# Latent attention: probabilities turned by TensorE instead of a second score product, row sums taken with the exponentials, and the first weights loaded a stage earlier

## What was changed

The product `turned`, the small product `top`, and the DMA that writes the maxima go away. `natural` uses three banks in place of two and runs over batches innermost; ScalarE takes the exponential straight from its result, with the maximum as bias and the row sum as a second output; four transposes on TensorE (`turn`) turn each tile of probabilities, and ScalarE and VectorE copy the results from PSUM in turns. `mix` multiplies in blocks of 128 columns, and in place of the product with ones it spreads the reciprocals of the row sums with a product by the identity. Four of the weight loads of stage D (`qbn`, `kvbK`, `owT`, `kvbV`) go to another place in the arena and are issued when stage E starts, not when it has ended.

```diff
...
             NH, QK, ROPE, R, QR, QT6 = 16, 96, 64, 32, 682, 6
+            NATURAL = (0, 1, 7)
             sD_w = sem("D_weights")
...
             sD_nr = sem("D_maxima")
-            sD_tp = sem("D_maxima_turned_psum")
-            sD_tc = sem("D_maxima_turned")
-            sD_mx = [sem("D_maxima_in_even_rows"), sem("D_maxima_in_odd_rows")]
-            sD_st = sem("D_turned_scores")
+            sD_tr = sem("D_probabilities_turned_psum")
+            sD_ta = sem("D_probabilities_turned_by_scalar")
+            sD_tv = sem("D_probabilities_turned_by_vector")
+            sD_rv = sem("D_reciprocal_sums")
+            sD_rc = sem("D_reciprocal_sums_spread")
             sD_ex = sem("D_exponentials")
...
             QBT = ar(QT6, NH * QK)
+            qa = ar(QT6, D)
+            at[0] = 14500
             qbn = ar(NH // 2, QT6 * P)
             kvbK = ar(NH // 2, R)
-            qa = ar(QT6, D)
             owT = ar(NH, D)
...
             C_ = ar(NT, R)
-            nbd, nbT_d = ar(2, 4), ar(2, P)
+            nbd, smd, rvd = ar(16), ar(16), ar(8)
+            Pn, rvb = ar(3, 512), ar(2, 4, 32)
             recd = ar(512)
...
 
-            GS = 16 * NH + 41
+            GS = 16 * NH + 27
 
             def D_sync(sp, si, inst):
+                if si:
+                    sp.wait_ge(s_x, NT * (si - 1))
+                sp.wait_ge(sD_s, 64)
+                sp.dma_start(qbn, d["D_qbn"]).then_inc(sD_s, 16)
+                sp.dma_start(kvbK, d["D_kvbK"]).then_inc(sD_s, 16)
+                sp.dma_start(owT, d["D_ow"].rearrange("(h p) e -> p h e", p=P)).then_inc(sD_s, 16)
+                sp.dma_start(kvbV, d["D_kvbV"]).then_inc(sD_s, 16)
                 if si:
...
                                  d["D_qbp"][j * P:(j + 1) * P, :, :]).then_inc(sD_w, 16)
-                sp.dma_start(qbn, d["D_qbn"]).then_inc(sD_w, 16)
-                sp.dma_start(kvbK, d["D_kvbK"]).then_inc(sD_w, 16)
                 sp.dma_start(qa, d["D_qa"].rearrange("(j p) e -> p j e", p=P)).then_inc(sD_w, 16)
-                sp.dma_start(owT, d["D_ow"].rearrange("(h p) e -> p h e", p=P)).then_inc(sD_w, 16)
-                sp.dma_start(kvbV, d["D_kvbV"]).then_inc(sD_w, 16)
                 sp.wait_ge(sD_pv, AT_VEC["folded"] + 6)
...
                 sp.dma_start(qa2, d["D_qaT"].rearrange("(k p) e -> p k e", p=P)).then_inc(sD_w, 16)
-                sp.dma_start(KTd[QK:QK + 1, :], d["ones"][0:B, :].rearrange("b x -> (b x)").unsqueeze(0)).then_inc(sD_w, 16)
-                for u in range(4 * NH):
-                    h, b = u // 4, u % 4
-                    sp.wait_ge(sD_tc, u + 1)
-                    if u >= 2:
-                        sp.wait_ge(sD_mx[u % 2], 16 * (u // 2))
-                    sp.dma_start(QTd[QK:QK + 1, h % 3, b * L:(b + 1) * L], nbT_d[0:4, u % 2, :]).then_inc(sD_mx[u % 2], 16)
 
...
                 mm = nc.tensor.matmul
-                pe.wait_ge(sD_w, 176)
+                if si:
+                    pe.wait_ge(s_x, NT * si)
+                pe.wait_ge(sD_s, 128)
 
...
                 pe.wait_ge(sD_pv, AT_VEC["rows"] + QT6)
+                pe.wait_ge(sD_w, 112)
                 for f in range(6):
...
                 transpose_tensor(pe, NRM[si], XN)
-                pe.wait_ge(sD_s, 64)
                 pe.wait_ge(sD_pv, AT_VEC["folded"] + 6)
...
                     last.then_inc(sD_kp, 1)
-                pe.wait_ge(sD_w, 240)
+                pe.wait_ge(sD_w, 160)
                 for T in range(NT):
...
                 def natural(u):
-                    h, b, t = u // 16, u // 4 % 4, u % 4
+                    h, t, b = u // 16, u // 4 % 4, u % 4
                     if t == 0:
                         pe.wait_ge(sD_qr, 4 * h + b + 1)
+                    if u >= 3:
+                        pe.wait_ge(sD_ex, u - 2)
+                    mm(bank[NATURAL[u % 3]][:, :], QTd[0:QK, h % 3, b * L + t * P:b * L + (t + 1) * P], KTd[0:QK, b * L:(b + 1) * L],
+                       start=True, stop=True).then_inc(sD_nat, 1)
+
+                def turn(u):
+                    pe.wait_ge(sD_ex, u + 1)
                     if u >= 2:
-                        pe.wait_ge(sD_nr, u - 1)
-                    mm(bank[u % 2][:, :], QTd[0:QK, h % 3, b * L + t * P:b * L + (t + 1) * P], KTd[0:QK, b * L:(b + 1) * L],
-                       start=True, stop=True).then_inc(sD_nat, 1)
-
-                def top(v):
-                    pe.wait_ge(sD_nr, 4 * v + 4)
-                    if v:
-                        pe.wait_ge(sD_tc, v)
-                    mm(bank[7][0:4, 0:P], nbd[:, v % 2, :], ident[:, :], start=True, stop=True).then_inc(sD_tp, 1)
-
-                def turned(s):
-                    h, t, b = s // 16, s // 4 % 4, s % 4
-                    if t == 0:
-                        pe.wait_ge(sD_mx[b % 2], 16 * ((4 * h + b) // 2 + 1))
-                    if s >= 2:
-                        pe.wait_ge(sD_ex, s - 1)
-                    mm(bank[2 + s % 2][:, :], KTd[0:QK + 1, b * L + t * P:b * L + (t + 1) * P], QTd[0:QK + 1, h % 3, b * L:(b + 1) * L],
-                       start=True, stop=True).then_inc(sD_st, 1)
+                        pe.wait_ge(sD_tv if u % 2 else sD_ta, u // 2)
+                    for j in range(4):
+                        last = nc.tensor.transpose(bank[2 + u % 2][:, j * P:(j + 1) * P], Pn[:, u % 3, j * P:(j + 1) * P], ident[:, :])
+                    last.then_inc(sD_tr, 1)
 
...
                     h, t = m // 4, m % 4
-                    pe.wait_ge(sD_ex, 4 * m + 4)
+                    cols = slice(t * P, (t + 1) * P)
+                    pe.wait_ge(sD_ta, 2 * m + 2)
+                    pe.wait_ge(sD_tv, 2 * m + 2)
                     if t == 0 and h:
                         pe.wait_ge(sD_od, h)
+                    for j in range(4):
+                        for b in range(B):
+                            mm(bank[4][32 * b:32 * b + 32, cols], C_[:, 4 * b + j, :], PTd[:, m % 2, b, j * P:(j + 1) * P],
+                               start=j == 0, stop=j == 3)
+                    pe.wait_ge(sD_rv, m + 1)
                     for b in range(B):
-                        mm(bank[4][32 * b:32 * b + 32, :], C_[:, 4 * b + t, :], PTd[:, m % 2, b, :], start=t == 0, stop=t == 3)
-                    for b in range(B):
-                        last = mm(bank[5][32 * b:32 * b + 32, :], ones[:, 0:32], PTd[:, m % 2, b, :], start=t == 0, stop=t == 3)
+                        last = mm(bank[5][32 * b:32 * b + 32, cols], rvb[:, m % 2, b, :], ident[:, :], start=True, stop=True)
                     last.then_inc(sD_mi, 1)
...
                 for g in range(GS):
-                    n, u, v, s = g % 16, g - 16, g // 4 - 5, g - 38
+                    n, u, s = g % 16, g - 18, g - 21
                     if 0 <= u < 16 * NH:
...
                     if 0 <= s < 16 * NH:
-                        turned(s)
-                    if n % 4 == 1 and 0 <= v < 4 * NH:
-                        top(v)
-                    if s % 4 == 1 and 0 <= s // 4 - 1 < 4 * NH:
+                        turn(s)
+                    if s % 4 == 2 and 0 <= s // 4 - 1 < 4 * NH:
                         mix(s // 4 - 1)
...
                 for g in range(GS):
-                    n, v, s = g % 16, g // 4 - 5, g - 38
-                    if 0 <= s < 16 * NH:
-                        act.wait_ge(sD_st, s + 1)
+                    n, u, s = g % 16, g - 18, g - 21
+                    if 0 <= u < 16 * NH:
+                        act.wait_ge(sD_nr, u + 1)
+                        if u >= 3:
+                            act.wait_ge(sD_tr, u - 2)
+                        if u >= 16:
+                            act.wait_ge(sD_rv, u // 4 - 3)
+                        nc.scalar.activation(Pn[:, u % 3, :], bank[NATURAL[u % 3]][:, :], ACT.Exp, bias=nbd[:, u % 16:u % 16 + 1],
+                                             accum_out=smd[:, u % 16:u % 16 + 1]).then_inc(sD_ex, 1)
+                    if 0 <= s < 16 * NH and s % 2 == 0:
+                        act.wait_ge(sD_tr, s + 1)
                         if s >= 8:
                             act.wait_ge(sD_mi, s // 4 - 1)
-                        nc.scalar.activation(PTd[:, s // 4 % 2, s % 4, :], bank[2 + s % 2][:, :], ACT.Exp).then_inc(sD_ex, 1)
-                    if n % 4 == 1 and 0 <= v < 4 * NH:
-                        act.wait_ge(sD_tp, v + 1)
-                        if v >= 2:
-                            act.wait_ge(sD_mx[v % 2], 16 * (v // 2))
-                        nc.scalar.activation(nbT_d[0:4, v % 2, :], bank[7][0:4, 0:P], ACT.Copy).then_inc(sD_tc, 1)
+                        nc.scalar.activation(PTd[:, s // 4 % 2, s % 4, :], bank[2][:, :], ACT.Copy).then_inc(sD_ta, 1)
+                    if s % 16 == 3 and 0 <= s // 16 - 1 < NH:
+                        h = s // 16 - 1
+                        act.wait_ge(sD_mi, 4 * h + 4)
+                        if h:
+                            act.wait_ge(sD_od, h)
```

(41 more changed lines are left out.)

## The computation

```python
# H=16 heads, QK=128 (64 plain + 64 rotary), VD=128, latent 32, B=4, S=512, D=256
q = rmsnorm(x @ q_a_w.T, q_a_ln) @ q_b_w.T
ckv = x @ kv_a_w.T
c, k_pe = ckv[..., :32], ckv[..., 32:]
kv = rmsnorm(c, kv_a_ln) @ kv_b_w.T           # k_nope and v of each head
q_pe, k_pe = _rope(q_pe, k_pe, S)
scores = einsum('bhsd,bhtd->bhst', query, key) / sqrt(128)
attn = softmax(scores)
out = einsum('bhst,bhtd->bhsd', attn, v).transpose(0, 2, 1, 3).reshape(B, S, 16 * 128)
return out @ o_w.T
```

## The kernel as it stood

| | us |
|---|---|
| time, median of 3 runs (lowest to highest) | 4668.34 (4667.81 to 4668.96) |
| the profiled execution's own time | 4669.45 |
| its span in the profile | 4667.6 |
| PE busy (share of the span) | 4272.5 (92%) |
| DVE, ACT, POOL busy | 2422.5, 1503.5, 1342.1 |
| between 4200 and 4300 us, in the slots of stage D: PE, DVE, ACT, POOL busy | 100.00, 34.41, 33.36, 22.70, at granted clock 1.00 |
| one maximum of 128x512 on DVE; one exponential of 128x512 on ACT (means there) | 0.690; 0.597 |
| one copy of 128x512 from PSUM by DVE (L1234) | 0.69 |
| norm of stage D on DVE: its last group starts, and takes | 3632.47, 5.26 |

### Its profile

One profiled execution on the slowest core, in us unless ns is written; L12 is line 12 of the kernel. 1 busy time (PEld: TensorE's weight loads), 2 busy tenths in 40 slices (PEclk: granted clock), 3 DMA queues, 4 the chain that ended last, 5 costly groups with the idle time before them and its releaser, 6 DMA issues.

```text
span 4667.6 us, 126328 instructions
## 1 busy us (share of the span) xinstructions
PE 4272.5 (92%) x56106; PEld 2979.7 (64%) x56106; DVE 2422.5 (52%) x4680; ACT 1503.5 (32%) x2372; POOL 1342.1 (29%) x1142
## 2 busy tenths in 40 slices
PE   5767999999999999999999987999996679999995
PEld 2335888888888888888888874453444433333334
DVE  4345666666776666767666642223444313333324
ACT  2113444443444444444444421111221023333330
POOL 0003444444444444444444430000000012222210
PEclk8888999999999999999999998998998789999997
DMA  1010000000000000000000001000000300000000
GB/s 54 0 41 28 24 10 12 24 10 24 10 9 24 11 25 10 9 24 9 24 10 12 10 4 36 0 13 1 2 1 19 91 1 1 1 1 1 1 1 19
DMA packets 67814, 70.75 MB, mean 15 GB/s; under 512 B 21257, under 2 KB 63113, under 8 KB 67113
## 3 DMA queue, kind: packets, MB, share of 16 engines
q1 hardware_dynamic: 67274, 62.66, 5.0%
HBM read 55.83 MB, written 4.46 MB: 13 GB/s over the span
## 4 chain that ended last, share of the span: by engine, by line
PE 90%; DVE 5%; ACT 1%; issue 1%; DMA 1%; SPq 1%; POOL 0%; DVEq 0%; POOLq 0%; ACTq 0%
PE ps L1507 9%; PE ps L1574 7%; PE ps L1594 7%; PE ps L1592 6%; PE ps L374 5%; PE ps L1097 5%; PE ps L1112 5%; PE ps L1679 4%; PE ps L1660 4%; PE ps L390 3%; PE ps L1087 3%; PE ps L1602 2%; PE ps L749 2%; PE ps L736 2%; PE ps L1651 2%; PE ps L1626 2%
## 5 line engine op out<-in xcount | busy, mean ns | idle before, releaser
L2043 DVE SCALAR_TENSOR_TENSOR XT<-ps,arena,XT 128x256 f32<-128x256 f32 x1344 | 642.9, 482 | 92.5 <-ACT XT L1789 60.3
L1917 POOL TENSOR_TENSOR arena<-arena 128x512 f32<-128x512 f32 x384 | 416.0, 1091 | 751.1 <-PE ps L1574 748.1
L1594 PE MATMUL ps<-arena 64*64 64x64 f32 x10240 | 571.9, 219 | 2.4 <-issue 2.4
L1594 PEld LDWEIGHTS ps<-arena 64*64 64x64 f32 x10240 | 513.2, 135 | 24.9 <-issue 24.9
L1592 PE MATMUL ps<-arena 64*64 64x64 f32 x8192 | 503.7, 220 | 22.5 <-ACT arena L1822 18.6
L1507 PE MATMUL ps<-arena,fold 128*128 128x268 f32 x1792 | 484.1, 403 | 11.9 <-DMA late<-in_B_wo 7.7
L1592 PEld LDWEIGHTS ps<-arena 64*64 64x64 f32 x8192 | 448.5, 135 | 57.3 <-ACT arena L1822 43.8
L1789 ACT ACTIVATE XT<-ps,arena 128x256 f32<-128x256 f32 x448 | 211.7, 472 | 771.7 <-PE ps L1507 771.7
L1284 DVE TENSOR_REDUCE arena<-ps 128x1 f32<-128x512 f32 x256 | 175.7, 690 | 432.6 <-PE ps L1097 432.5
L1574 PEld LDWEIGHTS ps<-fold,arena 64*64 64x64 f32 x10240 | 328.6, 135 | 73.3 <-issue 67.2
L1507 PEld LDWEIGHTS ps<-arena,fold 128*128 128x128 f32 x1792 | 319.9, 190 | 77.7 <-issue 7.9
(11 more groups left out here) (299 smaller groups left out, 7498.6 us busy)
## 6 DMA issues: line engine op xcount, KB each, us to landing
arena<-B_gam SPq DMA_DIRECT2D x128, 128.0 KB, 4.1
fold<-in_B_wqkv SPq DMA_DIRECT2D x8, 896.0 KB, 6.5
late<-in_B_wg SPq DMA_DIRECT2D x8, 384.0 KB, 7.3
late<-in_B_wo SPq DMA_DIRECT2D x8, 384.0 KB, 7.6
arena<-in_D_qbp SPq DMA_DIRECT2D x6, 512.0 KB
arena<-in_D_qbn SPq DMA_DIRECT2D x1, 3072.0 KB
X<-in_x SPq DMA_DIRECT2D x1, 2048.0 KB, 8.2
B_xn<-XN SPq DMA_DIRECT2D x1, 2048.0 KB, 7.9
```

The costliest lines, as they stand in the source:

```text
L1594: last = mm(dst[h:h + 64, 1, cols], Xm[h:h + 64, cols], TT[h:h + 64, n % 2, cols], start=True, stop=True)
L1917: tt(units(ML[:, l % 2, :]), units(W0[:, n % 2, :]), lev[:, l, :].unsqueeze(1).to_broadcast([P, 8, CH]), ALU.mult)\
L2043: ins = stt(dst, raw[:, :, 3 - far:CH + 3 - far], cwt[:, n // NC % 2, 4 * m + 3 - far:4 * m + 4 - far], dst, ALU.mult, ALU.add)
```

## On the chip

New time over old: 0.959, so faster.

| | before | after |
|---|---|---|
| time, median of 4 runs (lowest to highest), us | 4668.61 (4667.81 to 4668.96) | 4477.85 (4473.60 to 4478.59) |
| ratio (95% interval) | | 0.959 (0.9573 to 0.9606) |
| the profiled execution: its time, its span, us | 4669.45, 4667.6 | 4473.60, 4471.8 |
| PE, DVE, ACT busy, us | 4272.5, 2422.5, 1503.5 | 4099.9, 2481.5, 1606.9 |
| PE, DVE, ACT, POOL busy in 100 us of the slots (4000 to 4100 us after), us | 100.00, 34.41, 33.36, 22.70 | 99.25, 56.16, 61.52, 29.31 |

What follows compares the result with a forecast made beforehand. TensorE was taken to bound the slots, 64 rounds of 11.13 us. The sum was 4668 − 143 (shorter rounds) − 28 (early weights) = 4497 us, made 4503 for caution on gaps, range 4460 to 4550.

Steps and rivals of the forecast that it cites:

- the second score product: In each round of the slots: the four turned score products go away, 3.44 us less TensorE work.
- the maxima no longer turned: In each round of the slots: turning the maxima on TensorE goes away, 0.2 us less.
- the sums by ones: In each round of the slots: the row sums by a product with ones go away, 0.86 us less.
- That transposes are half the price of products: Turning tiles in the slots: sixteen transposes a round, read as 0.11 us each, taken as 0.12, so 1.9 us.
- three slots of room: In the slots: three banks give each tile about three slots for maximum and exponential.
- neither engine should set the pace: In the slots: VectorE (about 5.5 us of a round) and ScalarE (about 5) stay below TensorE's 8.9 us round.
- The early weights: Start of the stage: products start earlier, twelve heads end near 3659 not 3687; 28 us off, less if remaining weights land late.
- A new round: Four tiles in the slots: 3.44 + 1.9 + 1.1 + 0.25 + 1.7 + 0.5 of gaps = 8.9 us, saving 2.2 us x 64 = 143 us.
- mixing in blocks of 128 columns: In each round: 32 records of 128 columns, 0.9 us if the four column groups still overlap, taken as 1.1.
- The spread: In each round of the slots: spreading the reciprocals takes eight more records, 0.25 us.
- The further 6 us added to it out of caution: Whole kernel: a little caution on gaps moved the forecast from 4497 to 4503 us.
- The feared case: In the slots: 40 short records cost 0.11 us each, 4.4 us for 1.35; round 12 us, kernel 4695 us; slower: 3%.

## Afterwards

### Why the prediction was right, and which terms were off

- **The main cause of the measured outcome is that TensorE, which sets the pace of the attention slots, has 2.56 us less to do in each of 64 rounds of four tiles.** A round took 11.13 us before and 8.57 us after, and 64 x 2.56 = 164 us of the 190.8. With the new slots alone, and the weights fetched at the old place, the kernel took 4504.76 us, 163.7 less than before.
- **Where these 2.56 us come from.** A score product of 32-bit values over 512 columns costs TensorE 0.86 us, from start to start; four transposes of 128x128 cost 0.44 us. Putting four transposes in place of the second score product is worth 7.17 - 5.54 = 1.63 us a round, waits included, the maxima no longer turned 0.31, the sums by ones that became a spread of reciprocals 0.97 - 0.33 = 0.64, less 0.02 for mixing. The forecast had named all of these terms. Two of them had a run of their own, the transposes and the sums (next points); the second score product and the maxima were not changed alone, and their share is read from the rows. The rows of the kernel before that these differences start from, beside a first score product at 4202.72:

```profile
4206.25 0.38 PE L1104 MATMUL ps<-ident,arena 128*4 128x128 f32 x2
4206.56 1.12 PE L1097 MATMUL ps<-arena 96*128 96x512 f32 x2
4211.08 1.04 PE L1123 MATMUL ps<-arena,ones 128*32 128x512 f32 x8
4212.05 1.96 PE L1087 MATMUL ps<-XT,fold 128*96 128x512 f32 x4
```

- **That transposes are half the price of products** was taken from a row of another stage and held. With the transposes written as ordinary products with the identity, the kernel took 4577.53 us, 99.7 more, and a tile's turn 0.90 us in place of 0.44.
- **That TensorE's work, not the way of a tile through the engines, sets the round** held with a narrow margin, and not wholly. With the row sums put back on TensorE the kernel took 4526.17 us, 48.3 more. With only two banks for the scores it took 4500.61 us, 22.8 more, at the same TensorE work. The forecast had counted three slots of room as plenty; in fact a score product that started at 4101.52 had its exponential finished at 4104.49, 3.0 us later, and two short slots are 2.6 us. So the third bank was needed. And even with it TensorE waits ahead of the fourth group of transposes, 0.23 us a round or 15 us in all, by the rows for ScalarE's copy of an earlier tile (it ended at 4105.06, the group's first weight load began at 4105.17), where the forecast had said that neither engine should set the pace. VectorE was busy for 56.16 and ScalarE for 61.52 of 100 us, 4.8 and 5.3 us of a round (forecast 5.5 and 5): so the wait points to the order in their queues and not to their load, which no run tested.
- **The early weights** were forecast at 28 us, with VectorE's norm as the next thing in the way. From the end of the stage before to the first projection the way became 27.6 us shorter (202.9 to 175.3). With the early weights alone the kernel took 4643.60 us, 24.9 less; 2.3 us were given back at the start of the slots, where the granted clock was 0.63 in place of 0.79. The keys of four heads were folded under the norm and those of twelve after it (144 records, 21.83 us). These weights were fetched while stage E ran, and E was not longer for it: counted from the last long run of products ahead of it to its end (3537.75 to 3621.93 us) it is 84.2 us, and 84.2 too in the kernel with the new slots and the weights fetched late. Before (3539.64 to 3625.28) it is 85.6, as one group of 64 products in it took 10.23 us at a granted clock of 0.71 and not 8.76 at 0.84. No wait for the remaining weights is on the chain.
- **The terms that were mis-sized.** A new round was forecast at 8.9 us, with 1.1 for mixing in blocks of 128 columns and 0.5 of gaps; these measured 0.90 and 0.23 (one wait in a round, ahead of the fourth group of transposes). The spread measured 0.33 for a forecast 0.25, the projection 1.80 for 1.7, the transposes 1.86 for 1.9. The sum is 0.33 us too much a round, 21 us in all, about the distance from the sum of 4497 us to 4477.85. The forecast had also read about 0.6 us of gaps out of the old round; with projection (1.80), mixing and sums (0.88 + 0.97) and the maxima (0.31) as the rows have them, which it took at 1.7, 1.7 and 0.2, only 0.29 us are left. So the terms were the right ones, and their errors went both ways and partly cancelled. The further 6 us added to it out of caution went the wrong way.
- **The feared case**, narrow products that cost 0.11 us each because they don't overlap, did not occur: 32 records of 128 columns took 0.90 us, 0.028 each, with four column groups in turns.

### What to carry to other kernels

Where TensorE is busy throughout and 32-bit scores are made twice to have them both ways round, make them once and turn the result: two passes over 512 columns become one over 128 columns four times, about half the price (0.44 us for 0.86 here), provided that other engines have room for one more copy from PSUM. Take row sums where the exponential is made, and bring the reciprocals to the other layout with a product of 128 columns. Before the way through other engines gets as short as this, count the slots from product to exponential against the banks; one bank more was 23 us here. Then look at what stands ahead of a maximum or a copy in the queues of the other engines: the 0.23 us wait that is left in each round is 15 us here, an estimate of what another order could give, which no run tried. And when a wait for weights is removed, look at what stands behind it: here VectorE's norm, 12.5 us.

### What the runs showed of the hardware

- A 32-bit transpose leaves one record and costs 0.11 us for 128x128; the same as a product with the identity leaves two and costs 0.22 (0.90 us for four). The weight load of 128x128 of each record (0.14 us as recorded, three in a row 0.36) ran beside the records: 0.11 us is a quarter of the 0.43 us that a record over 512 columns takes.
- Narrow products that went to four column groups in turns lost next to nothing by being short: 32 records of 128 columns took 0.90 us, where 8 records of 512 had taken 0.88. The Trainium skill, "TensorEngine Tiling (Array Packing)", section Performance Considerations, Instruction Overhead, says that each matmul has about 60 cycles of overhead, so that one with a free dimension of 1 takes as long as one of 60; at 2.4 GHz that is 0.025 us, an estimate from that page. The 0.028 us a record here don't contradict it; no run here has blocks of fewer columns.
- The granted clock stayed at 1.00 (the 2.4 GHz level) in the new slots, where sixteen transposes stand in every round, between 4000 and 4100 us with PE busy for 99.25. The Trainium skill, "TensorE: Matmul & The Clock Gate", Part 4: PE-mode transpose, says that the full clock does not engage for transpose mode, which does not count as busy in the same way. This trace doesn't show such an effect where products stand between the transposes; for transposes alone no run here shows it.
- Folding the keys ran at a granted clock of 0.50 (the 1.2 GHz level) both times, for 28.78 us before and 21.83 after. Before, TensorE had stood idle for 34 us ahead of it; after, it had worked for 6.0 of the 12.8 us ahead of it. The windows (us, busy time and records of PE, PEld, DVE, ACT, POOL, then granted clock, DMA share, GB/s), first of after, then of before:

```profile
3634.71:3656.54 21.83, 21.83 (x148) 21.77 (x152) 4.67 (x14) 0.00 (x0) 0.00 (x0) 0.50 0.31 67
```

```profile
3658.76:3687.54 28.78, 28.78 (x196) 28.71 (x200) 5.37 (x15) 0.00 (x0) 0.00 (x0) 0.50 0.00 1
```

- An exponential of 128x512 that takes a bias for each row and also sums its rows took 0.688 us and 0.196 us to read the sum, in place of 0.597 us with neither; the next operation on ScalarE started 0.67 us after its start (4102.01 to 4102.68), where a copy is followed after 0.60 (4100.42 to 4101.02), so bias and sum together cost about 0.07 us; no run has one without the other.
